# Attention: two quads of heads share the column groups of the values' product, one turning to tokens instead of two

### What does this kernel compute?

```python
def _L1_attn_ref(hidden_states, Wq, bq, Wk, bk, Wv, bv, Wo, bo):
    ...  # HEADS = 16, HEAD_DIM = 8
    q = (hidden_states @ Wq.T + bq).reshape(b, s, HEADS, HEAD_DIM)
    k = (hidden_states @ Wk.T + bk).reshape(b, s, HEADS, HEAD_DIM)
    v = (hidden_states @ Wv.T + bv).reshape(b, s, HEADS, HEAD_DIM)
    q = q * SCALE
    scores = jnp.einsum('bqhd,bkhd->bhqk', q, k)
    probs = jax.nn.softmax(scores.astype(jnp.float32), axis=-1).astype(scores.dtype)
    out = jnp.einsum('bhqk,bkhd->bqhd', probs, v).reshape(b, s, d)
    return out @ Wo.T + bo
```

### What does the change do?

The values' product gives each column group of 32 to two heads, one of each of two neighbouring quads: the first has its 8 features in columns 0 to 7 and its sum in column 16, the second in columns 8 to 15 and 17. `v_pad` has zeros in the other head's columns, and the four passes of two quads accumulate in one region of `ps_o`. The copies to SBUF are half as large (256 instead of 512 columns), four transposes in one turn of `ps_misc` take the place of eight in two turns, and `normalise` runs once over both token tiles (256 columns instead of twice 128, the reciprocal 32 instead of twice 16). `pad_v` is two GpSimd operations of 128 columns instead of one of 256. The features come out in another order, for which the host permutes the rows of `a_wo` and `a_bv`.

```diff
-        oT_pad = m.sbuf("a_oT_pad", [P, AG, S])
-        inv_sum = m.sbuf("a_inv_sum", [P, TPS, AH])
-        o_tok = m.sbuf("a_o_tok", [P, 2, TPS, AH, AD])
+        oT_pad = m.sbuf("a_oT_pad", [P, HALVES, S])
+        inv_sum = m.sbuf("a_inv_sum", [P, TPS * AH // 2, 2])
+        o_tok = m.sbuf("a_o_tok", [P, 2, TPS, D])
...
+        def own_columns(padded, g, first=0, n=AD):
+            return padded.rearrange("p (b g q) e -> p b g q e", g=2, q=UNIT)[:, :, g, :, first + n * g:first + n * (g + 1)]
...
             def pad_v(s, p, r):
...
-                nc.gpsimd.tensor_tensor(v_pad[:, p, :, :, 0:AD].rearrange("p t h e -> p (t h) e"),
-                                        v_tok[:, p].rearrange("p t (h e) -> p (t h) e", h=AH),
-                                        zeros[:].unsqueeze(1).to_broadcast([P, TPS * AH, AD]), ALU.add
-                                        ).then_inc(v_padded, 1)
+                for g in range(2):
+                    ins = nc.gpsimd.tensor_tensor(own_columns(v_pad[:, p].rearrange("p t h e -> p (t h) e"), g),
+                                                  v_tok[:, p].rearrange("p t (a g q e) -> p (t a) g q e", g=2, q=UNIT,
+                                                                        e=AD)[:, :, g],
+                                                  zeros[:].unsqueeze(1).unsqueeze(1).to_broadcast([P, 2 * TPS, UNIT, AD]),
+                                                  ALU.add)
+                ins.then_inc(v_padded, 1)
...
-            def normalise(t):
-                def step(s, p, r):
-                    after(dve, otok_done, TPS * s + t + 1)
-                    o = ps_misc[:].rearrange("p (h e) -> p h e", h=AH)
-                    nc.vector.reciprocal(inv_sum[:, t], o[:, :, AD]).then_inc(inv_done, 1)
...
+            def normalise(s, p, r):
+                after(dve, otok_done, s + 1)
+                o = ps_misc[:].rearrange("p (n e) -> p n e", e=APAD)
+                nc.vector.reciprocal(inv_sum[:], o[:, :, 2 * AD:2 * AD + 2]).then_inc(inv_done, 1)
+                after(dve, inv_done, s + 1)
+                after(dve, oT_done, s - 1)
+                nc.vector.tensor_tensor(o_tok[:, p].rearrange("p t (n g e) -> p (t n) g e", g=2, e=AD),
+                                        o[:, :, 0:2 * AD].rearrange("p n (g e) -> p n g e", g=2),
+                                        inv_sum[:].unsqueeze(3).to_broadcast([P, TPS * AH // 2, 2, AD]), ALU.mult
+                                        ).then_inc(otok_copied, 1)
...
-                           (stats_of, 0), (maximum(2), 3), (settle, 0), (normalise(0), 5), (stats3_of, 6), (settle3, 6),
-                           (maximum(3), 3), (moments3, 6), (moments, 0), (maximum(4), 3), (normalise(1), 5),
+                           (stats_of, 0), (maximum(2), 3), (settle, 0), (normalise, 5), (stats3_of, 6), (settle3, 6),
+                           (maximum(3), 3), (moments3, 6), (moments, 0), (maximum(4), 3),
...
-                    nc.scalar.copy(oT_pad[:, 2 * half:2 * half + 2], ps_o[:]).then_inc(o_copied, 1)
+                    nc.scalar.copy(oT_pad[:, half], ps_o[:, half]).then_inc(o_copied, 1)
...
-                            ins = nc.tensor.matmul(ps_o[q * APAD:(q + 1) * APAD, g % 2], v_pad[:, p, t, g * UNIT + q],
-                                                   pT[:, (2 * g + t) % PT_RING, q], start=t == 0, stop=t == TPS - 1,
-                                                   skip_group_check=True)
+                            ins = nc.tensor.matmul(ps_o[q * APAD:(q + 1) * APAD, g // 2], v_pad[:, p, t, g * UNIT + q],
+                                                   pT[:, (2 * g + t) % PT_RING, q], start=g % 2 == 0 and t == 0,
+                                                   stop=g % 2 == 1 and t == TPS - 1, skip_group_check=True)
...
-                     ("token0", 5, otok_copied, 2, 0), ("qk", 1, qk_copied, 1, 0),
-                     ("token1", 5, otok_copied, 2, 1), ("max0", 3, maxT_copied, 2, 0), ("v", 1, v_copied, 1, 0),
+                     ("token", 5, otok_copied, 1, 0), ("qk", 1, qk_copied, 1, 0), ("max0", 3, maxT_copied, 2, 0), ("v", 1, v_copied, 1, 0),
...
+            def by_token(s, p, r):
+                after(pe, o_copied, HALVES * (s + 1))
+                misc_free("token", s)
+                for t in range(TPS):
+                    for half in range(HALVES):
+                        n = t * HALVES + half
+                        ins = nc.tensor.transpose(ps_misc[:, n * P:(n + 1) * P], oT_pad[:, half, t * P:(t + 1) * P], ident[:])
+                ins.then_inc(otok_done, 1)
...
-                           (transpose_h, 1), E[2], (by_token(0), 5), M[3], E[3], (project_qk, 1), (values(0), 4), M[4],
-                           E[4], (by_token(1), 5), M[5], E[5], (values(1), 4), (transpose_max(0), 3), M[6], E[6],
+                           (transpose_h, 1), E[2], (by_token, 5), M[3], E[3], (project_qk, 1), (values(0), 4), M[4],
+                           E[4], M[5], E[5], (values(1), 4), (transpose_max(0), 3), M[6], E[6],
```

More of the change, by code:

```diff
@@ L1211, in _ @@
             dve.wait_ge(preset_v, 1)
-            nc.vector.memset(v_pad[:, :, :, :, AD:AD + 1], 1.0).then_inc(preset_v, 1)
+            for g in range(2):
+                ins = nc.vector.memset(own_columns(v_pad[:].rearrange("p b t h e -> p (b t h) e"), g, 2 * AD, 1), 1.0)
+            ins.then_inc(preset_v, 1)
             dve.wait_ge(bias_sum, 1)
@@ L1333, in step @@
                     after(act, o_done, AG * s + 2 * half + 2)
-                    after(act, otok_done, TPS * s)
-                    nc.scalar.copy(oT_pad[:, 2 * half:2 * half + 2], ps_o[:]).then_inc(o_copied, 1)
+                    after(act, otok_done, s)
+                    nc.scalar.copy(oT_pad[:, half], ps_o[:, half]).then_inc(o_copied, 1)
                 return step
@@ L1476, in transpose_o @@
             def transpose_o(s, p, r):
-                after(pe, otok_copied, TPS * (s + 1))
+                after(pe, otok_copied, s + 1)
                 misc_free("oT", s)
@@ L1480, in transpose_o @@
                     ins = nc.tensor.transpose(ps_misc[:, t * P:(t + 1) * P],
-                                              o_tok[:, p, t].rearrange("p h e -> p (h e)"), ident[:])
+                                              o_tok[:, p, t], ident[:])
                 ins.then_inc(oT_done, 1)
@@ L1502, in by_half, with by_pair @@
     return np.ascontiguousarray(weight.reshape(-1, HALVES, HH, AD).transpose(0, 1, 3, 2).reshape(-1, D))
+def by_pair(rows):
+    return np.ascontiguousarray(rows.reshape(HALVES, 2, UNIT, AD, -1).transpose(0, 2, 1, 3, 4).reshape(D, -1))
 SEL = S // 8
@@ L2021, in layouts @@
          "shared_down": f0["w_down"].T.reshape(EB, P, D).transpose(1, 0, 2),
-         "a_wq": by_half(a1["Wq"].T), "a_wk": by_half(a1["Wk"].T), "a_wv": a1["Wv"].T, "a_wo": a1["Wo"].T,
+         "a_wq": by_half(a1["Wq"].T), "a_wk": by_half(a1["Wk"].T), "a_wv": a1["Wv"].T, "a_wo": by_pair(a1["Wo"].T),
          "a_bq": by_half(a1["bq"][None]).T, "a_bk": by_half(a1["bk"][None]).T,
-         "a_bv": on_all(a1["bv"]).T, "a_bo": on_all(a1["bo"]),
+         "a_bv": by_pair(on_all(a1["bv"]).T), "a_bo": on_all(a1["bo"]),
          "d_rw": on_all(f1["router_w"][:, 0]), "d_rb": on_all(f1["router_b"]),
```

### What did one profiled run look like?

One profiled execution on the slowest core, in us unless ns is written; L12 is line 12 of the kernel. 1 busy time (PEld: TensorE's weight loads), 2 busy tenths in 40 slices (PEclk: granted clock), 3 DMA queues, 4 the chain that ended last, 5 costly groups with the idle time before them and its releaser, 6 DMA issues. The chain is left out here.

```text
span 1264.3 us, 30826 instructions
## 1 busy us (share of the span) xinstructions
PE 1009.4 (80%) x9288; PEld 722.4 (57%) x9289; DVE 764.9 (60%) x1576; ACT 649.4 (51%) x1294; POOL 744.7 (59%) x1517
## 2 busy tenths in 40 slices
PE   5688888749999989169999999999999999315265
PEld 4577777528976666146666666666666665103053
DVE  4466666465533343236777777777777776436981
ACT  4355556412223333127777777778777877204112
POOL 3365655517745555456677777777777774572412
PEclk9899999869999999658999999999999999656687
DMA  4700000031122222533344444444444442110000
GB/s 169 289 17 0 0 0 0 4 115 52 51 67 77 74 73 59 151 109 95 109 122 119 120 123 126 126 120 121 124 126 124 124 127 83 46 41 11 0 2 17
DMA packets 92930, 104.74 MB, mean 83 GB/s; under 512 B 11198, under 2 KB 76734, under 8 KB 92490
## 3 DMA queue, kind: packets, MB, share of 16 engines
q1 hardware_dynamic: 85530, 82.73, 22.6%
q0 software_dynamic: 5760, 11.68, 2.9%
q10 hardware_dynamic: 1584, 9.60, 2.0%
HBM read 62.48 MB, written 40.67 MB: 82 GB/s over the span
## 5 line engine op out<-in xcount | busy, mean ns | idle before, releaser
L1239 DVE TENSOR_REDUCE a_neg_max<-a_slot 128x4 f32<-128x1024 f32 x256 | 312.0, 1222 | 135.1 <-PE a_slot L1380 128.3
L1328 ACT ACTIVATE a_pT<-a_slot 128x1024 f32<-128x1024 f32 x256 | 257.8, 1020 | 84.0 <-PE a_slot L1394 79.2
L1394 PE MATMUL a_slot<-a_q_stack,a_k_stack 75*128 75x256 bf16 x1024 | 156.1, 275 | 15.7 <-ACT a_pT L1328 12.0
L1380 PE MATMUL a_slot<-a_k_stack,a_q_stack 72*128 72x256 bf16 x1024 | 158.8, 279 | 7.6 <-DMA a_k_stack<-part_dram 6.7
L1409 PE MATMUL a_ps_o<-a_pT,a_v_pad 128*32 128x256 f32 x2048 | 139.1, 385 | 0.0
L315 DVE TENSOR_TENSOR r_score<-ps_score,r_decay 128x512 f32<-128x512 f32 x128 | 84.8, 686 | 71.7 <-PE ps_score L446 68.3
L1380 PEld LDWEIGHTS a_slot<-a_k_stack,a_q_stack 72*128 72x128 bf16 x1024 | 91.3, 99 | 59.6 <-issue 30.4
L1394 PEld LDWEIGHTS a_slot<-a_q_stack,a_k_stack 75*128 75x128 bf16 x1024 | 92.7, 98 | 52.9 <-DVE a_neg_max L1239 39.1
L666 POOL DMA_INDIRECT y_rows<-m_total,m_token x80 | 76.5, 957 | 76.4 <-ACT m_total L799 61.2
L354 ACT ACTIVATE r_h<-x,r_shift,r_rstd 128x128 f32 (+1 forms) x128 | 56.2, 486 | 79.2 <-POOL r_shift L242 66.7
L659 POOL DMA_INDIRECT sorted_in<-h,m_slot x64 | 64.1, 1001 | 46.1 <-DVE h L721 28.1
(11 more groups left out here) (286 smaller groups left out, 2309.1 us busy)
## 6 DMA issues: line engine op xcount, KB each, us to landing
a_q_stack<-part_dram SPq DMA_DIRECT2D x64, 288.0 KB
a_k_stack<-part_dram SPq DMA_DIRECT2D x64, 288.0 KB
part_dram<-a_part SPq DMA_DIRECT2D x64, 192.0 KB, 2.7
sorted_in<-h ACTq DMA_DIRECT2D x10, 528.0 KB, 17.5
m_xe<-sorted_in SPq DMA_DIRECT2D x40, 132.0 KB, 2.2
expert_up<-in_eu_dram ACTq DMA_DIRECT2D x1, 4096.0 KB, 13.7
part_dram<-a_part SPq DMA_DIRECT2D x64, 64.0 KB, 2.1
x_rows<-x SPq DMA_DIRECT2D x32, 128.0 KB, 3.4
```

Source lines behind the costliest of these rows:

```text
L1239: nc.vector.tensor_reduce(neg_max[:, p, half, t, g * UNIT:(g + 1) * UNIT], slots[SLOT_OF["m", j]][:], AX.X, ALU.max, negate=True).then_inc ...
L1328: nc.scalar.activation(pT[:, j % PT_RING], slots[SLOT_OF["e", j]][:], ACT.Exp).then_inc(e_read, 1)
L1380: ins = nc.tensor.matmul(slots[SLOT_OF["m", j]][:, q], q_stack[0:QK_ROWS, p, half, head, t * P:(t + 1) * P], k_stack[0:QK_ROWS, p, half, h ...
L1394: ins = nc.tensor.matmul(slots[SLOT_OF["e", j]][:, q], k_stack[0:EXP_ROWS, p, half, head, t * P:(t + 1) * P], q_stack[0:EXP_ROWS, p, half, ...
```

### What were the times without the change?

| what | value |
| --- | --- |
| time, median of 3 runs | 1266.8 us |
| the profiled execution: time, span | 1266.09 us, 1264.3 us |
| busy over the span: PE, DVE, ACT, POOL | 80%, 60%, 51%, 59% |
| busy from 900 to 1000 us, inside the attention: PE, PEld, DVE, ACT, POOL | 96.38, 65.55, 76.32, 78.24, 78.39 us |
| granted clock of TensorE in that stretch | 1.00 |
| `by_token(0)` (L1458) begins, in two batches two apart | 800.75 us, 833.03 us |
| mean of one `a_neg_max` (L1239), one `a_pT` (L1328) | 1222 ns, 1020 ns |
| weight loads of the products for the exponentials (L1394): idle before them, put down to DVE's maxima | 39.1 us over the attention |

### Did it help?

New time over old: 1.0043, so close to no change.

The changed kernel takes 1272.85 us (median of 15 runs, 1270.85 to 1277.88) beside 1267.39 us for the kernel before (median of 15 runs). The ratio is 1.0043, with a 95% interval of 1.0032 to 1.0055: slower, by about 5.5 us. The profiled execution spans 1270.9 us; that of before spanned 1264.3 us. From 900 to 1000 us TensorE's granted clock is 1.00 in both.

What follows compares the result with a forecast made beforehand. Attention-stage order was taken as held by short repeating slot waits, though TensorE is over 95% busy. Removed turning 0, plus about 4 us for the later weight load, less a little for slack: 1270 us, range 1261 to 1275.

Steps and rivals of the forecast that it cites:

- The removed turning is worth nothing: Attention stage, between two score products: the 0.44 us a batch freed on TensorE becomes a longer wait (0.24 to 0.68 us).
- E5: Not a run: TensorE's attention-stage score product for the exponentials, overwriting M4's slot; forecast to keep waiting for the maximum (806.08).
- Less work on VectorE and ScalarE is worth nothing: VectorE's second normalising and ScalarE's smaller copies end where they are not awaited, so dropping or shrinking them gains nothing.
- The wait in front of the projections: At the first turning: the longer normalising delays the projections' weight load 0.12 to 0.17 us, about 4 us over 32 batches.
- "a little" where the head of a batch has slack: Unsized deduction from the roughly 4 us loss, for slack at the head of a batch.
- The way to be faster: Attention stage: the slot wait is not rigid, half of 14 us arrives, about 1259 us; chance of over 0.2% faster 0.19.
- Padding in two halves on GpSimd: GpSimd's padding as two operations costs perhaps 0.15 us, before parts that have some slack.

### Why was the prediction right?

**The main cause.** The changed kernel is 5.5 us slower because the one normalising that is left handles 256 columns and 32 sums instead of 128 and 16, and TensorE's next projections wait for it: they need the shared PSUM bank that it reads. The reciprocal takes 357 ns instead of 258 in the same place, the product 424 ns instead of 291, together 0.23 us. Before, the normalising had ended just as TensorE came to the projections, so a longer one holds it up. The projections' weight load starts 1.60 us behind the first turning instead of 1.30 us, and a steady batch takes 16.43 us instead of 16.14. With only these two instructions put back to their old sizes and all else of the change in place, the kernel took 1265.98 us, 0.9996 of before (0.9986 to 1.0005).

**The removed turning is worth nothing: right.** The prediction held that the freed 0.44 us of TensorE would become a wait for the maximum that frees the slot. A score product (M4), VectorE's maximum of it, and the product that overwrites its slot (E5) follow one another in 2.02 us, before and after. With four transposes that nobody reads put back there the kernel took 1273.33 us against 1272.85 without them, and the wait of the exponentials' products for the maxima, 39.1 us before the change and 52.2 with it, was 39.0 us again.

**Less work on VectorE and ScalarE is worth nothing: right in the steady batches.** VectorE is busy 7.5 us less and ScalarE 11.3 us less over the span. With the normalising at its old size they were busy even less, and a steady batch took 16.20 us, no less than the 16.14 of before. Whether the savings help in the first batches, which gained a little, was not tested apart.

**The wait in front of the projections: right in kind, too small in size.** The prediction put the delay at 0.12 to 0.17 us and took 0.13 for the sum, 4 us. This is the term of the sum that was mis-sized: it measured 0.29 us a steady batch, over twice as much. The prediction counted the product's 128 more columns rightly (0.13 us) and almost left out the reciprocal, whose 16 more sums cost 0.10 us: with the reciprocal alone put back to 16 sums the steady batch fell from 16.43 to 16.34 us. Another 0.06 us a batch stayed with both at their old sizes, so it is of neither; its cause stays open.

**Why the total was still near: in part luck.** The prediction multiplied a loss that was too small (0.13 us) by too many batches (32), and the two errors partly cancelled. A loss of 0.29 us in all 32 batches would be 9.3 us; only the 22 that the kernel runs in a loop lose it, 6.4 us. The ones written out ahead of the loop lose 0.11 us (16.68 to 16.79 us), and with the normalising at its old size they even gained 0.13 us (16.68 to 16.55 us). So the rest of the change does help there; the prediction allowed only for "a little" where the head of a batch has slack. In that part every turn of the bank is written with waits for all the other turns, so one turn less means fewer waits; that this is the cause is only argued.

**The way to be faster: did not happen, and where it lies was shown.** The prediction allowed for the case that the slot wait would give way, for about 1259 us. It did not: the 2.02 us stayed. With the single turning and its normalising moved behind the projections, to the place of the second, the kernel took 1252.55 us, 0.9885 of before (0.9869 to 0.9902). The later place holds 0.68 us of waiting that the turning can fill. In the earlier place the turning, TensorE's 0.36 us of standing ahead of it and the normalising all lay in front of the projections; with the place empty only a wait of 0.39 us came in their stead, and the way to the projections became 0.43 us shorter.

**Padding in two halves on GpSimd.** It takes 2 times 399 ns instead of 611, 0.19 us more, where 0.15 was expected. In the run with the normalising at its old size it was present too, and the time was that of before. It was not tested alone: of a steady batch it can cost at most the 0.06 us that stayed open there, if nothing else of the change gave time back.

### What carries over to other kernels?

A busy share over 95% does not say that removed work is time won: in a fixed order, find the waits next to the work, and ask whether the chain across them goes through what is removed (here product, maximum, next product took 2.02 us with the removed work and without it). Where two equal pieces are merged into one, choose the place for the one that stays: drop the piece that no wait would absorb, and keep the one that fills a wait. When several small operations become one wider operation, its single result comes later than the first of the old ones did; look at who waited for that first one.

### What did the runs show of the hardware?

The reciprocal reading PSUM grew by about 0.10 us for 16 more sums, some 6.2 ns each: from 258 to 357 ns in the first turning's place, and from 247 to 347 ns in the second's (the kernel before, and the run with the single turning moved there). The product reading PSUM and SBUF grew by 133 ns for 128 more columns, 1.04 ns each (291 to 424 ns). An f32 sum was thus some six times as dear in this reciprocal as an f32 element in this product, and even 16 of them count on a tight path.

The Trainium skill, in the page "VectorE: DVE Perf Modes", under "The perf-mode tier table", puts `tensor_tensor` with any PSUM operand at 1×, which is one result a cycle. Under "Specifications" the same page of the Trainium skill gives VectorE's clock as 0.96 GHz. From these two the estimate is 133 ns for 128 more columns, and this case's product agrees with its 133 ns.

With the product's duration the same (0.29 us), the weight load behind it came 0.34 and 0.40 us behind the product's start in alternating batches of the kernel before, and 0.40 us in every batch read of the kernel with the short normalising. With the product of 0.42 us it began 0.12 us behind the product's end. Why the distance from the product's end to the load is 0.05 us in some batches and 0.11 to 0.12 us in others stays open.
